# An audio tower on eight cores: the ranking of gathered tiles without its seventeenth values, and casts of places on GpSimd

## The chip, the cores and the metric

The kernel runs on the 8 cores of one Trainium2 chip. Every core runs the same program on its own input order. The time is the device time of the slowest core in microseconds (us). Engines are named as in the profile: PE is the tensor engine (TensorE), PEld its weight loads, DVE is VectorE, ACT is ScalarE, POOL is GpSimd, SP is the queue engine that issues most transfers.

## What is computed

Four sequences of 750 rows of 64 features pass through a tower: a window attention, then four attention layers and their feed-forward layers, added to a running sum `h`. The change touches one of them, the product-key layer (`_L2_ffn_ref`), cut here to what matters:

```python
# P = 2 sides, HEADS = 8, NUM_KEYS = 64, PK_TOPK = FINAL_TOPK = 16
sim = jnp.einsum('pbnhd,pkhd->pbnhk', q, pk_keys)          # 2 sides x 64 scores per token and head
scores, idx = jax.lax.top_k(sim, PK_TOPK)                  # 16 best of each side
index = idx[0][..., :, None] + (idx[1] * NUM_KEYS)[..., None, :]
score = scores[0][..., :, None] + scores[1][..., None, :]  # 16 x 16 pairs
final_scores, pk_idx = jax.lax.top_k(score, FINAL_TOPK)    # 16 best pairs
final_scores = jax.nn.softmax(final_scores, axis=-1)
k = jnp.einsum('bnhk,bnhkd->bnhd', kv_scores, keys_table[ind])
v = jnp.einsum('bnhk,bnhkd->bnhd', kv_scores, values_table[ind])
# then causal attention per head with q, k, v, and an output projection
```

## The kernel before

A core works on two sequences at once through the first layers and then on one sequence (`own_sequence`), of 744 token slots in 6 tiles of 124 (`P`, `NT`). The product-key layer is in that part. Its 8 heads go in 4 pairs (`g` = 0 to 3). For each pair:

- **Ranking.** `side_scores` makes the 64 scores of 2 sides x 2 heads of a tile, `copy_sides` takes them to SBUF, `rank_sides` finds the 16 best of each and the seventeenth (steps 0 to 4: maximum of 8, replace, maximum of 8, replace, and a reduce over what is left). `candidates` on GpSimd adds the 52 pairs that can be among the best 17. `rank_pairs` ranks these in the same five steps. `cut` puts the threshold of a token midway between the sixteenth and the seventeenth pair and centres the best scores on it. The ranking of pair 0 runs alone, in `first_cuts`. That of pair `g` + 1 runs inside the main loop of pair `g`, in `key_pair`, one tile in every 13 of the 96 steps, its steps spread by `SIDE_STEPS` and `PAIR_STEPS`. The order on VectorE is written out by hand; `RankSteps` counts finished steps on a semaphore, and a step of sides or pairs waits for the last one of its own row.
- **Main loop** (`key_pair`, lines 2573 to 2725). Three units (`UNITS`): head 0 with both halves of the tokens, head 1 with the second half. In each step PE computes the scores of 128 pairs of keys (L2624), ScalarE takes the exponential (L2661), VectorE keeps what lies over the cut (L2704) and PE multiplies by the table (L2651). Four buffers of each kind lie between the engines. After a unit VectorE ends it with one product (L2693).
- **Gathered tiles.** Head 1 of tiles 0 to 2 (`GATHERED` = 3) has no unit. Its 16 rows are fetched from memory instead, by an indirect transfer each, into a ring of 8 rows (`gather`, GpSimd, L2316), and weighed and summed by VectorE (`weigh_row`, L2326 and L2329), 48 rows a loop. For these tiles `rank_sides` and `rank_pairs` also note the places of the best values, with `max_index`, as uint32 (`SIDE_AT`, `PAIR_AT`), and turn them into float32 by a cast on VectorE in step 4 (`SIDE_KEY`, `PAIR_PLACE`).
- **Keys.** `pair_keys` (GpSimd) makes the key number of each candidate from `SIDE_KEY`. `mark_picks` (VectorE) marks in a 16 x 52 table which candidate each pick is, by comparing with `PAIR_PLACE`; `marked_keys` (GpSimd) multiplies by the key numbers; `sum_keys` (VectorE) adds up; `whole_keys` (GpSimd) turns the sums into uint32. For pair 0 this runs in `first_scores`, for the others in the attention behind each loop (`softmax_attention` with `following`), where the marks stand at i = 3, 4 and 6 and the sums at i = 7, 8 and 9 of its steps. The first 8 gathers follow there.

`chain` makes an engine wait for its own previous instruction. A block (`Tower.block`) ends with a barrier of all engines (the waits on L454), and GpSimd begins each block by clearing semaphores. `keep` issues matmuls on nothing, to keep PE busy in gaps.

## Time and profile before

| what | us |
|---|---|
| median of the three runs | 1739.67 |
| the three runs | 1747.51, 1717.96, 1739.67 |
| the profiled execution | 1722.28 |
| its span on the slowest core (core 3) | 1720.3 |
| spans of all cores | 1707.2 to 1720.3 |
| PE busy in the span | 1480.4 (86%) |
| DVE busy | 1035.3 (60%), 3487 instructions |
| POOL busy | 379.2 (22%), 542 instructions |

In the span of core 3 the first ranking (`first_cuts`) lies from about 830 to 876 us, `first_scores` from 876 to 891, and the four main loops begin at 891.0, 1040.9, 1186.9 and 1332.3; the attentions that prepare the next pair lie between them. The span runs from the first to the last instruction of a core; the profiled execution's own time lies 2 us above it. Rows of the timeline give start and duration in us, engine, line and operation, tiles and shapes, how many instructions were merged, and in brackets the idle time of the engine before them and what ended it. On VectorE durations overlap with the next instruction's start, so the distance from start to start is what an instruction takes of the engine.

### The profile page before, as it was taken

Reading aid. Unit: us, or ns where it says so; the run is one execution under the profiler, and the core shown is the slowest. Engines: PE = TensorE matmul, PEld = TensorE weight load, DVE = VectorE, ACT = ScalarE, POOL = GpSimd, SP = SyncE. Lnnn points to the kernel's source line nnn. Section 1 sums busy time; section 2 is a strip of 40 time slices with the busy share of each in tenths; the row PEclk is TensorE's granted clock in tenths of the full one; section 3 lists DMA queues with packets and bytes.
Section 4 is the critical chain, followed back from the end, with each engine's and each line's share of the span. In section 5 each row is a group of like instructions: output and inputs, shape, how many; then the busy total and the mean of one; then the engine's idle time right before and its main releaser. Section 6 shows DMA issues by size and latency. Waiting matters only on the chain. (4 is left out here: it accounts for less than half of the span.)

```text
span 1720.3 us, 30268 instructions; the slowest of 8 cores (1707.2 to 1720.3 us)
## 1 busy us (share of the span) xinstructions
PE 1480.4 (86%) x8111; PEld 1020.6 (59%) x8111; DVE 1035.3 (60%) x3487; ACT 692.6 (40%) x1329; POOL 379.2 (22%) x542
## 2 busy tenths in 40 slices
PE   7988999899996788988668988998898998778787
PEld 4656567675576555566554565565565656565655
DVE  5656743555346555334768977977986775443534
ACT  3245452225531255423324544445444553333232
POOL 2100001000011000000248635824743740000200
PEclk9999998999998999888979998999999999998988
DMA  6300000000002300000011212222131211000000
GB/s 173 90 1 1 1 1 1 1 1 1 1 1 69 123 2 2 1 1 1 2 45 45 79 58 69 70 72 66 35 110 30 54 27 57 13 12 13 1 1 3
DMA packets 28795, 57.36 MB, mean 33 GB/s; under 512 B 14648, under 2 KB 18488, under 8 KB 27096
## 3 DMA queue, kind: packets, MB, share of 16 engines
q1 hardware_dynamic: 13272, 42.94, 8.1%
q0 software_dynamic: 15360, 12.49, 3.1%
q8 instruction: 73, 1.20, 0.3%
q14 instruction: 90, 0.74, 0.2%
HBM read 50.36 MB, written 0.10 MB: 29 GB/s over the span
## 5 line engine op out<-in xcount | busy, mean ns | idle before, releaser
L469 PE MATMUL psum<-nothing_bf,ident_bf 124*124 124x248 bf16 x2324 | 306.1, 292 | 68.5 <-PEq L454 52.9
L2651 PE MATMUL psum<-hidden,tables 128*128 128x372 f32 x768 | 316.4, 497 | 27.5 <-issue 14.0
L469 PEld LDWEIGHTS psum<-nothing_bf,ident_bf 124*124 124x124 bf16 x2324 | 279.4, 149 | 87.5 <-issue 83.9
L2316 POOL DMA_INDIRECT gathered_rows<-in_rows,picked_keys x192 | 248.9, 1296 | 96.3 <-issue 41.0
L2661 ACT ACTIVATE hidden<-psum 128x372 f32<-128x372 f32 x384 | 183.1, 481 | 196.7 <-PE psum L2624 147.1
L2624 PE MATMUL psum<-score_parts,pair_of_keys 128*128 128x372 f32 x384 | 236.6, 618 | 7.8 <-PEq L454 7.8
L2704 DVE SCALAR_TENSOR_TENSOR hidden<-psum,hidden 128x372 f32<-128x372 f32 x384 | 202.4, 535 | 37.8 <-ACT hidden L2661 16.5
L2651 PEld LDWEIGHTS psum<-hidden,tables 128*128 128x128 f32 x768 | 132.2, 193 | 106.2 <-issue 77.9
L1030 POOL TENSOR_TENSOR probs_t_of_part<-probs_t_of_part,weights_shared 124x124 f32<-124x124 f32 x48 | 23.5, 495 | 382.9 <-ACT probs_t_of_part L956 369.2
L2624 PEld LDWEIGHTS psum<-score_parts,pair_of_keys 128*128 128x128 f32 x384 | 74.8, 196 | 54.1 <-issue 11.0
L463 ACT ACT_TABLE_LOAD x47 | 60.3, 1283 | 94.5 <-PEq L454 94.4
L1866 ACT ACTIVATE expert_hidden<-psum,weights_sequences 128x496 f32<-128x496 f32 x108 | 66.7, 674 | 45.7 <-PE psum L1804 45.4
L1881 DVE TENSOR_TENSOR expert_hidden<-expert_hidden,psum 128x496 f32<-128x496 f32 x96 | 60.9, 666 | 37.6 <-ACT expert_hidden L1866 31.9
L1372 DVE TENSOR_REDUCE block_maxima<-psum 124x4 f32<-124x496 f32 x96 | 53.7, 604 | 25.8 <-PE psum L1273 18.6
L850 DVE TENSOR_REDUCE neg_max_of_part<-psum 124x1 f32<-124x744 f32 (+4 forms) x66 | 42.7, 648 | 43.1 <-PE psum L773 36.6
L929 ACT ACTIVATE probs<-psum,neg_max_of_part 124x744 f32<-124x744 f32 (+4 forms) x66 | 43.2, 655 | 59.5 <-DVE neg_max_of_part L851 53.0
L1804 PE MATMUL psum<-token_parts,mixture_weight_parts 128*128 128x496 f32 x216 | 63.1, 399 | 2.0 <-PEq L454 2.0
L2329 DVE SCALAR_TENSOR_TENSOR weighed_rows<-gathered_rows,row_weights,weighed_rows 124x128 f32<-124x128 f32 x180 | 61.4, 341 | 0.0
L1804 PEld LDWEIGHTS psum<-token_parts,mixture_weight_parts 128*128 128x128 f32 x216 | 38.6, 188 | 27.1 <-issue 21.2
L2184 POOL MEMSET qt_of_part<- 64x752 f32 x1 | 0.7, 719 | 237.6 <-SPq L454 237.6
L1270 PE MATMUL psum<-head_keys,head_queries 128*124 128x496 f32 (+3 forms) x128 | 42.1, 394 | 11.6 <-DVE head_queries L1396 5.4
L1822 PE MATMUL psum<-expert_hidden,weights_sequences 128*64 128x496 f32 x216 | 51.1, 592 | 0.2 <-DVE expert_hidden L1881 0.2
(577 smaller groups left out, 2571.3 us busy)
## 6 DMA issues: line engine op xcount, KB each, us to landing
tables<-in_tables SPq DMA_DIRECT2D x8, 2048.0 KB, 8.4
windows<-in_x SPq DMA_DIRECT2D x12, 504.0 KB
score_parts<-score_parts SPq DMA_DIRECT2D x48, 93.0 KB
gathered_rows<-in_rows,picked_keys POOLq DMA_INDIRECT x192
layer_weights<-in_layers SPq DMA_DIRECT2D x5, 480.0 KB, 4.3
tables<-in_pack_late SPq DMA_DIRECT2D x1, 1872.0 KB, 7.9
weights_own<-in_pack_own SPq DMA_DIRECT2D x1, 1718.0 KB, 11.0
expert_hidden<-in_mixture SPq DMA_DIRECT2D x1, 1152.0 KB, 12.8
```

The source lines that it names most:

```text
L463: act.preload_act_table(func)
L469: pe.matmul(self.bank(bank)[0:P, 0:2 * P], self.identb[:, :], self.still[:, :], start=True, stop=True)
L1372: dve.tensor_reduce(BM(n)[:, a, 4 * h:4 * h + size[h]], B[0:P, 0:size[h] * P].rearrange("p (b c) -> p b c", c=P), AX.X, ALU.max).then_inc( ...
L1804: last = pe.matmul(U(n), wt, src[:, cols(h)], start=(k == 0), stop=(k == 1))
L1866: act.activation(G(n), U(n), ACT.Gelu, bias=hidden_bias(e, c)).then_inc(s["hidden_act"], 1)
L1881: dve.tensor_tensor(G(n), G(n), B(n // 2), ALU.mult).then_inc(s["hidden_used"], 1)
L2316: pool.indirect_dma_start(row, None, self.dram["rows"], bass.IndirectOffsetOnAxis(ap=self.KEYS[:, i:i + 1], axis=0))\
L2329: ins = dve.scalar_tensor_tensor(total, row, weight, total, ALU.mult, ALU.add)
L2624: pe.matmul(Z(n), self.PICK[:, 128 * (c % 8):128 * (c % 8) + 128], self.SPLIT[:, u, c // 8, 0:width(u)], start=True, stop=True).then_inc(s ...
L2651: pe.matmul(KV(u), self.TABLES[u // 2][:, 128 * c:128 * c + 128], PK(m), start=(c == 0), stop=(c == NC - 1)).then_inc(s["pv_ready"], 1)
L2661: act.activation(E(n), Z(n), ACT.Exp).then_inc(s["exp_ready"], 1)
L2704: dve.scalar_tensor_tensor(PK(n), Z(n), 0.0, E(n), ALU.is_gt, ALU.mult).then_inc(s["picked"], 1)
```

## The change

For the gathered tiles (t < 3):

- In `rank_sides` the seventeenth value is found for head 0 only (groups 0 and 2 of 4), and in step 3 the two sides of head 1 are no longer replaced after their places are noted. The seventeenth column of head 1 in `V16` is set once to the lowest number by a memset in `first_cuts`.
- In `rank_pairs` head 1 is ranked over 50 candidates in place of 52 (the last two use the seventeenth values), and in step 3 it isn't replaced after its places are noted. Step 4 still takes its maximum of 8.
- Both casts of step 4 leave VectorE. `PAIR_PLACE` is cast on GpSimd for all three tiles as the first instruction of the block that makes the keys, and `mark_picks` waits for it; `SIDE_KEY` is cast at the head of `pair_keys`.
- `whole_keys` casts the sums tile by tile, each when its tile is summed, instead of once for all.

The cut of head 1 is used for no unit in these tiles; there it only centres the scores ahead of the exponential, and the weights are divided by their sum.

```diff
@@ -748,10 +748,12 @@
                 @block.gpsimd
                 def _(pool):
                     link = self.chain(pool, s["step_pool"])
+                    link(pool.tensor_copy(self.PAIR_PLACE, self.PAIR_AT))
                     self.pair_keys(pool, link, following)
                     for t in range(GATHERED):
                         self.marked_keys(pool, t)
-                    self.whole_keys(pool, link)
+                    for t in range(GATHERED):
+                        self.whole_keys(pool, link, t)
                     for i in range(RING):
                         self.gather(pool, i)
 
@@ -2219,16 +2221,17 @@
             if t >= 2:
                 dve.wait_ge(s["candidates_ready"], t - 1)
         if step == 4:
-            if t < GATHERED:
-                dve.tensor_copy(self.SIDE_KEY[:, t], self.SIDE_AT[:, t])
-            dve.tensor_reduce(v16[:, :, 16], sides, AX.X, ALU.max).then_inc(s["sides_ranked"], 1)
+            some = slice(0, 4, 2 if t < GATHERED else 1)
+            dve.tensor_reduce(v16[:, some, 16], sides[:, some], AX.X, ALU.max).then_inc(s["sides_ranked"], 1)
             return
         for g in range(4):
             if step % 2 == 0:
                 last = dve.max(v16[:, g, 8 * r:8 * r + 8], sides[:, g])
             else:
                 if t < GATHERED and g % 2:
-                    dve.max_index(self.SIDE_AT[:, t, g // 2, 8 * r:8 * r + 8], v16[:, g, 8 * r:8 * r + 8], sides[:, g])
+                    last = dve.max_index(self.SIDE_AT[:, t, g // 2, 8 * r:8 * r + 8], v16[:, g, 8 * r:8 * r + 8], sides[:, g])
+                    if r:
+                        continue
                 last = dve.match_replace(out=sides[:, g], in_to_replace=v16[:, g, 8 * r:8 * r + 8], in_values=sides[:, g], imm_value=LOWEST)
         last.then_inc(s["rank_steps"], steps.ended("sides"))
 
@@ -2239,15 +2242,17 @@
         steps.wait(dve, "pairs")
         if step == 0:
             dve.wait_ge(s["candidates_ready"], t + 1)
-        if step == 4 and t < GATHERED:
-            dve.tensor_copy(self.PAIR_PLACE[:, t], self.PAIR_AT[:, t])
         for h in range(2):
+            gathered = t < GATHERED and h == 1
+            pairs = cand[:, h, 0:PAIRED - 2] if gathered else cand[:, h, :]
             if step % 2 == 0:
-                last = dve.max(top[:, h, 8 * r:8 * r + 8], cand[:, h, :])
+                last = dve.max(top[:, h, 8 * r:8 * r + 8], pairs)
             else:
-                if t < GATHERED and h:
-                    dve.max_index(self.PAIR_AT[:, t, 8 * r:8 * r + 8], top[:, h, 8 * r:8 * r + 8], cand[:, h, :])
-                last = dve.match_replace(out=cand[:, h, :], in_to_replace=top[:, h, 8 * r:8 * r + 8], in_values=cand[:, h, :], imm_value=LOWEST)
+                if gathered:
+                    last = dve.max_index(self.PAIR_AT[:, t, 8 * r:8 * r + 8], top[:, h, 8 * r:8 * r + 8], pairs)
+                    if r:
+                        continue
+                last = dve.match_replace(out=pairs, in_to_replace=top[:, h, 8 * r:8 * r + 8], in_values=pairs, imm_value=LOWEST)
         if step < 4:
             last.then_inc(s["rank_steps"], steps.ended("pairs"))
         else:
@@ -2275,6 +2280,7 @@
 
     def pair_keys(self, pool, link, g):
 
+        link(pool.tensor_copy(self.SIDE_KEY, self.SIDE_AT))
         a, b = self.SIDE_KEY[:, :, 0, :], self.SIDE_KEY[:, :, 1, :]
         link(pool.tensor_scalar(b, b, float(NK), float(NK * NK * g), ALU.mult, ALU.add))
         at, several = 0, lambda x, n: x.broadcast_to((P, GATHERED, n))
@@ -2291,6 +2297,7 @@
 
     def mark_picks(self, dve, t):
 
+        dve.wait_ge(self.s["step_pool"], 1)
         shape = (P, PICKS, PAIRED)
         dve.tensor_tensor(self.marks(t), self.w("places")[0:P].unsqueeze(1).broadcast_to(shape),
                           self.PAIR_PLACE[:, t].unsqueeze(2).broadcast_to(shape), ALU.is_equal).then_inc(self.s["mask_ready"], 1)
@@ -2305,10 +2312,10 @@
         dve.wait_ge(self.s["prod_ready"], t + 1)
         dve.tensor_reduce(self.KEY_SUM[:, PICKS * t:PICKS * t + PICKS], self.marks(t), AX.X, ALU.add).then_inc(self.s["ranked"], 1)
 
-    def whole_keys(self, pool, link):
-
-        pool.wait_ge(self.s["ranked"], GATHERED)
-        link(pool.tensor_copy(self.KEYS, self.KEY_SUM))
+    def whole_keys(self, pool, link, t):
+
+        pool.wait_ge(self.s["ranked"], t + 1)
+        link(pool.tensor_copy(self.KEYS[:, PICKS * t:PICKS * t + PICKS], self.KEY_SUM[:, PICKS * t:PICKS * t + PICKS]))
 
     def gather(self, pool, i):
 
@@ -2435,6 +2442,7 @@
                 for rows in [q[0:D, :] for q in QM] + [q[D:128, :] for pair in self.AQ for q in pair]:
                     link(pool.memset(rows, 0.0))
                 link(pool.memset(self.PAIR_KEY[:, :, PAIRED - 2:PAIRED], 0.0))
+                link(pool.memset(self.V16[:, :, 1:4:2, 16], LOWEST))
                 for t in range(NT):
                     self.candidates(pool, t)
                     if t == GATHERED:
@@ -2545,9 +2553,12 @@
         with self.block() as block:
             @block.gpsimd
             def _(pool):
+                link = self.chain(pool, self.s["step_pool"])
+                link(pool.tensor_copy(self.PAIR_PLACE, self.PAIR_AT))
                 for t in range(GATHERED):
                     self.marked_keys(pool, t)
-                self.whole_keys(pool, self.chain(pool, self.s["step_pool"]))
+                for t in range(GATHERED):
+                    self.whole_keys(pool, link, t)
 
             @block.tensor
             def _(pe):
```

## Rows read from the trace of the kernel before

**Rows 1.** Busy time by stretch; columns as in its header line; three stages
```profile
core 3: us, PE busy (x) PEld busy (x) DVE busy (x) ACT busy (x) POOL busy (x), PEclk, DMA share, GB/s
832.00:867.50 35.50, 17.93 (x100) 14.12 (x101) 31.04 (x263) 12.21 (x23) 13.86 (x67) 0.78 0.00 1
...
1040.80:1141.30 100.50, 92.53 (x310) 56.60 (x310) 90.15 (x426) 49.00 (x106) 61.98 (x94) 0.95 0.23 64
...
1332.00:1419.00 87.00, 81.73 (x298) 52.84 (x298) 65.15 (x150) 46.17 (x100) 51.80 (x40) 0.99 0.17 40
```

**Rows 2.** Timeline of VectorE in the first ranking: start, duration, engine, line, operation
```profile
834.64 0.07 DVE L2232 MATCH_VALUE_LOAD side_scores<-best_of_side,side_scores 124x8 f32 x1
...
834.83 0.08 DVE L2232 MATCH_VALUE_LOAD side_scores<-best_of_side,side_scores 124x8 f32 x1
...
837.67 0.18 DVE L2223 CAST side_keys<-side_places 124x32 f32<-124x32 uint32 x1
837.76 0.41 DVE L2224 TENSOR_REDUCE best_of_side<-side_scores 124x4 f32<-124x256 f32 x1
...
872.02 0.35 DVE L2351 TENSOR_REDUCE pair_cut<-best_pairs 124x12 f32<-124x192 f32 x1 [0.56 <-ACT best_pairs L2363]
```

**Rows 3.** Timeline of PE at the end of the first ranking's block
```profile
867.70 8.39 PE L469 MATMUL psum<-nothing_bf,ident_bf 124*124 124x248 bf16 x57
```

**Rows 4.** Timeline of VectorE, second loop: the reduces of tiles 2 to 5
```profile
1083.69 0.41 DVE L2224 TENSOR_REDUCE best_of_side<-side_scores 124x4 f32<-124x256 f32 x1
...
1097.66 0.41 DVE L2224 TENSOR_REDUCE best_of_side<-side_scores 124x4 f32<-124x256 f32 x1
...
1110.84 0.41 DVE L2224 TENSOR_REDUCE best_of_side<-side_scores 124x4 f32<-124x256 f32 x1
...
1123.55 0.41 DVE L2224 TENSOR_REDUCE best_of_side<-side_scores 124x4 f32<-124x256 f32 x1
```

**Rows 5.** Waits from 1040 to 1150: total us, times, longest
```profile
DVE best_pairs L2246 <- POOL pair_candidates L2272: 3.5, 5, 1.3
```

**Rows 6.** Timeline of GpSimd, second loop; in brackets its idle time and releaser
```profile
1069.64 1.29 POOL L2316 DMA_INDIRECT gathered_rows<-in_rows,picked_keys  x1 [1.48 <-DVE weighed_rows L2329]
...
1072.52 1.09 POOL L2265 TENSOR_TENSOR pair_candidates<-best_of_side 124x32 f32<-124x32 f32 x5
...
1073.91 0.34 POOL L2272 TENSOR_TENSOR pair_candidates<-best_of_side 124x2 f32<-124x2 f32 x2
...
1084.59 1.40 POOL L2316 DMA_INDIRECT gathered_rows<-in_rows,picked_keys  x1 [1.04 <-DVE weighed_rows L2329]
...
1112.09 1.29 POOL L2316 DMA_INDIRECT gathered_rows<-in_rows,picked_keys  x1 [0.27 <-issue]
```

**Rows 7.** Timeline of the first attention that prepares the next pair of heads
```profile
995.16 1.49 PE L769 MATMUL psum<-picked_kv,attention_queries 128*124 128x512 f32 x4 [1.04 <-PEq L454]
995.59 0.23 POOL L2279 TENSOR_SCALAR side_keys<-side_keys 124x48 f32<-124x48 f32 x1 [15.77 <-POOLq L454]
...
1005.62 1.02 DVE L2295 TENSOR_TENSOR hidden<-weights_own,pair_place_numbers 124x832 f32<-124x832 f32 x1
```

**Rows 8.** Timeline of first_scores: marks, the product behind the copies, sums, cast
```profile
876.39 1.02 DVE L2295 TENSOR_TENSOR hidden<-weights_own,pair_place_numbers 124x832 f32<-124x832 f32 x1 [2.19 <-PEq L454]
...
878.85 5.68 PE L2488 MATMUL psum<-hidden_of_part,key_head_weights 128*128 128x372 f32 x12 [1.66 <-DVE total_parts L2527]
...
882.91 2.54 DVE L2295 TENSOR_TENSOR hidden<-weights_own,pair_place_numbers 124x832 f32<-124x832 f32 x1
...
887.43 2.85 DVE L2306 TENSOR_REDUCE picked_key_numbers<-hidden 124x16 f32<-124x832 f32 x3
890.43 0.22 POOL L2311 CAST picked_keys<-picked_key_numbers 124x48 uint32<-124x48 f32 x1 [2.89 <-DVE picked_key_numbers L2306]
```

**Rows 9.** Busy time by stretch: the first steps of three loops; PEclk is the granted clock
```profile
891.00:905.60 14.60, 14.55 (x43) 9.95 (x43) 10.23 (x49) 5.50 (x12) 11.06 (x9) 0.71 0.65 165
...
1040.80:1055.10 14.30, 13.66 (x43) 9.17 (x43) 11.03 (x51) 6.36 (x15) 3.87 (x3) 0.76 0.44 120
...
1186.90:1198.00 11.10, 10.59 (x43) 7.35 (x43) 10.73 (x52) 6.51 (x15) 3.87 (x3) 1.00 0.56 152
```

## Prediction

> **What bounds the kernel now.** I read the busy time by stage first, to see which engine fills the stages that the change touches; then the vector engine's own sequence in the ranking, to price what is taken out of it; then the distance from tile to tile, to see how much of a removed vector instruction comes off the clock on the wall; then who waits for whom around it.
>
> By stage [rows 1] there are two kinds of ranking. In the first one (`first_cuts`, 832 to 867.5 us) VectorE is busy 31.0 of 35.5 us and the tensor engine 17.9: the ranking alone sets the pace. In the loop of `key_pair` with a ranking in it (1040.8 to 1141.3) PE is busy 92.5 of 100.5 us and VectorE 90.2, and it takes 100.5 us; the last loop, the same 96 steps without a ranking, takes 87.0 us with VectorE at 65.2. So the ranking costs some 13 us of wall a loop, because 96 steps of VectorE with it are longer than 96 steps of PE without it. There are three such loops and one `first_cuts`.
>
> **What goes, per gathered tile.** Three tiles of six are gathered. Each loses on VectorE:
> - two MATCH_REPLACE8 of the sides in step 3 and one of the pairs, each with its value load: from one pair's start to the next start is 0.19 us [rows 2], 3 x 0.19 = 0.57;
> - two casts, one of the sides and one of the pairs, each at 0.09 (837.67 to the reduce [rows 2]): 0.18;
> - half of the seventeenth-value reduce. 256 elements take 0.41 us, 192 elements 0.35 [rows 2], so 64 elements are 0.06 and 128 elements would take about 0.29: 0.12.
>
> Together 0.87 a tile, 2.6 a ranking, 10.4 over four rankings. Two columns less in the pair instructions of head 1 are a few ns each: nothing.
>
> **First ranking.** VectorE hardly waits here, and at its end PE's `keep` starts when the pairs of tile 4 are ranked [rows 3] and closes the block at 876.09. Tiles 0 to 2 lie ahead of that, so all of it moves: -2.6 (2.3 to 2.7; less if a wait on the ranking's own counter stays where the instruction went).
>
> **Three loops.** A natural experiment lies in the trace [rows 4]: from the reduce of tile 2 to that of tile 3 (gathered sides and pairs, and one end of a unit) are 13.97 us; from tile 4 to tile 5 (neither gathered, also one end of a unit) 12.71. The gathered interval has 4 index searches of the sides and 2 of the pairs more, taken at the 0.19 of a MATCH_REPLACE8, and the two casts (0.18): 1.32 us of VectorE work for 1.26 of wall. So 0.9 to 0.95 of a removed microsecond comes off, 2.4 a loop. Against it: GpSimd's candidates. VectorE waits for them in five of six tiles, 3.5 us together [rows 5], and GpSimd reaches them only after a gather that VectorE's weighing releases (idle 1.48 and 1.04 us before it [rows 6]). What is removed before that release carries through; the reduce and the casts behind it (0.12 + 0.18 = 0.30 a tile) lengthen VectorE's wait instead. If all of these are lost, a loop gives 2.6 - 0.9 = 1.7. I take 2.1, between; three loops -6.3 (5.1 to 7.9). When the tiles come sooner, GpSimd is next to be late: its idle before the last gathers of tiles 1 and 2, less the 0.27 that lies between any two gathers, is 2.0 us [rows 6], and has to hold the 1.8 that two tiles save; in tile 4 it has none left (0.27).
>
> **What is added.** In each block that makes the keys GpSimd first casts `PAIR_PLACE` and `mark_picks(0)` waits for it. In the attention GpSimd starts 0.43 us behind PE (995.16 and 995.59 [rows 7]); the mark comes at 1005.62, so the cast has over nine microseconds of cover. The cast of `SIDE_KEY` and its link are two more short steps ahead of `pair_keys`, needed only after that mark: cover of the same size, cost 0; if the cover were gone they would cost about 0.4 each. In `first_scores` there is no cover: the mark is VectorE's first instruction (876.39), and PE waits 1.66 us for the copies behind it [rows 8]. The cost is GpSimd's late start 0.43, plus a cast like the one at 890.43 (0.22), plus 0.15 to hand over (that cast starts 0.15 after the sums end at 890.28): +0.8, once (0.4, if the late start is not there, to 1.0). No row has a cast from uint32 on GpSimd; the bounds are the 0.22 of the other direction and the 0.18 of VectorE's. Three casts of `whole_keys` instead of one: two lie beside VectorE's later sums, the last has 16 columns in place of 48 and lies where the one lay: 0, at best -0.03. The memset of `V16` and the casts ahead of `pair_keys` in the first block lie in GpSimd's idle time: 0.
>
> VectorE and GpSimd do collide: a mark issued at 882.91 while GpSimd ran its product took 2.54 us, where the one at 876.39 took 1.02 [rows 8]. Eight whole-key casts more (12 for 4) could at worst hold VectorE 0.2 each, +1.6 in all. I take 0, as the instructions beside them are a reduce with one input and copies from PSUM.
> The Trainium skill (SBUF — State Buffer, "Who interferes with whom") says that VectorE and GpSimd hold a shared port pair exclusively, that two SBUF inputs on VectorE collide with a GpSimd instruction that reads SBUF, and that a reduce never does. The 2.54 agrees. By that rule the extra casts block no reduce and cost 0, and the sum stays; without it 1.6 would come on top. It also speaks against moving work to GpSimd beside the marks: there the second to issue waits for the whole of the first.
>
> **Sum.** -2.6 - 6.3 + 0.8 = -8.1 us. The ends are -10.2 (2.7 + 7.9 - 0.4) and -4.8 (2.3 + 5.1 - 1.0 - 1.6). The profiled execution took 1722.3 us, 1720.3 of it the span, so it would take 1714.2. The median of the three runs shown is 1739.7, 17.4 above it: the runs fall near 1718 to 1722 or near 1740 to 1748, for a reason the change does not touch. Against the median: 1739.7 - 8.1 = 1731.6.
>
> **Rivals.**
> - *GpSimd's queue takes the loops' gain.* Gathers are 1.56 us apart (1.29 and 0.27), 7.4 fall in a tile (13 steps at 4/7), and the candidates take 1.73 (1072.52 to 1074.25) [rows 6]: 13.3 us in an interval of 14.0. If GpSimd sets the interval, VectorE only waits longer for the candidates. Then the loops give 0 to 1 us each. For it: no idle in tile 4 [rows 6]. Against it: it is idle 2.0 us in tiles 1 and 2, and eight rows of ring let it lag. Time, at about 0.4 a loop: -2.6 - 1.2 + 0.8 = -3.0, 1736.7.
> - *The tensor clock falls (the slower side).* Behind an attention the loop starts on a fragile clock: the first stretch, up to the reduce of tile 0, took 14.6 us at a granted 0.71 in the first loop, 14.3 at 0.76 in the second and 11.1 at 1.00 in the third [rows 9]. So one stretch partly at the lower level costs 3.2. Less VectorE work moves the gaps in front of PE in all seven loops and attentions behind the first ranking. Two new stretches leave -1.7; from three on it is slower than before: 3 x 3.2 - 8.1 = +1.5, 1741.2. For it: two of three loops start below full speed already. Against it: the change leaves the attention's order, and the last loop runs without such a loss.
> - *The same, lost instead.* If the stretches at the lower level of the first two loops vanish, -8.1 - 6.4 = -14.5, 1725.2.
> - *The new wait binds in the attention.* It would need GpSimd over nine microseconds late; nothing shows that.
>
> **How the numbers follow.** Forecast 0.62; GpSimd's queue 0.20; new stretches 0.08; stretches lost 0.07; anything else 0.03. Likeliest 1731.6; its own working range on the median is 1729.5 to 1734.9. The median itself wanders more than the change moves it: the lowest run less 10.2 is 1707.8, the highest less 3 is 1744.5, and I cut both a little, to 1709 and 1743. A measurement of this kernel tells about 2% from no change, 35 us, and no case reaches that alone: only an unlucky draw of the two groups of runs could. Faster 0.04, same 0.93, slower 0.03.
>
> **What would show it.** VectorE loses 96 instructions (12 x 8); in `first_cuts` tile 0's reduce comes at about 837.3 on this clock, and the reduces of tiles 0 to 3 are some 0.9 us closer together; the interval 13.97 becomes about 13.2 while 12.71 stays. PE's product behind the copies in `first_scores` waits 0.8 us longer. If VectorE's wait for the candidates grows from 3.5 us to above 5 in a loop, GpSimd's queue has it. If `mark_picks(0)` shows an idle time ahead of it in the attention, the cover was wrong. If first steps of a loop differ by 3 us, look at the granted clock and nowhere else.

## The result, and the profile after

The changed kernel takes 1713.72 us (median of 20 runs, 1710.40 to 1756.95); the kernel before, run beside it, 1722.84 (20 runs, 1716.41 to 1764.16). The ratio is 0.9952, 95% interval 0.9933 to 0.9971: 8.3 us less, 5 to 12. Comparisons here leave out runs in which the cores of a die were held back by a lower clock. The profiled execution of the changed kernel spans 1712.1 us on its slowest core (core 0), 1701.4 to 1712.1 on all.

The page of the changed kernel, part 1:

```profile
PE 1474.3 (86%) x8111; PEld 1020.8 (60%) x8111; DVE 1026.3 (60%) x3391; ACT 693.7 (41%) x1329; POOL 383.2 (22%) x559
```

VectorE has 96 instructions less (3487 to 3391). Busy time by stretch, with the two loops that answer to those of [rows 1]:

```profile
core 0: us, PE busy (x) PEld busy (x) DVE busy (x) ACT busy (x) POOL busy (x), PEclk, DMA share, GB/s
...
1038.90:1137.50 98.60, 91.05 (x310) 55.60 (x310) 87.45 (x401) 49.03 (x106) 62.05 (x94) 0.97 0.24 65
1330.00:1416.50 86.50, 84.77 (x314) 57.43 (x314) 66.61 (x151) 47.25 (x100) 51.82 (x40) 0.96 0.17 40
```

The slowest core is another one in each execution, so I compared the traces as means over the 8 cores, from instruction to instruction:

| stretch | before | after | change | forecast |
|---|---|---|---|---|
| first ranking, from its first maximum to PE's first product of `first_scores` | 42.62 | 40.16 | -2.5 | -2.6 |
| from there to the first step of the first loop | 15.92 | 16.35 | +0.4 | +0.8 |
| three loops with a ranking | 102.16, 99.37, 99.81 | 101.55, 97.84, 97.78 | -4.2 | -6.3 |
| three attentions and the last loop | 223.22 | 224.13 | +0.9 | 0 |
| behind the last loop, no line changed | 298.20 | 295.37 | -2.8 | 0 |
| up to the first ranking | 828.27 | 828.22 | 0 | 0 |

The sum is -8.2 (the mean span went from 1713.3 to 1705.1), and the forecast's was -8.1. That they agree is luck: only the first row came as it was worked out. The +0.9 of the attentions and the last loop is within what that stretch does anyway (222.0 to 224.6 us in nine of the twelve experiments below). The experiments ask for the other two: what kept 2 us in the loops, and what took 2.8 where nothing was changed.

**The loops.** VectorE's reduces in the second loop, which answer to [rows 4]. The gathered tiles' reduce is the smaller one; it took 0.28 us, I had put it at 0.29:

```profile
1052.65 0.28 DVE L2225 TENSOR_REDUCE best_of_side<-side_scores 124x2 f32<-124x128 f32 x1
...
1066.76 0.28 DVE L2225 TENSOR_REDUCE best_of_side<-side_scores 124x2 f32<-124x128 f32 x1
...
1079.96 0.28 DVE L2225 TENSOR_REDUCE best_of_side<-side_scores 124x2 f32<-124x128 f32 x1
```

The next three follow at 1093.87, 1107.20 and 1120.41. So the intervals from tile 0 to tile 3 are 14.11, 13.20 and 13.91 (14.67, 13.69 and 13.97 before, medians of the cores). The one that I read as a natural experiment, 13.97, became 13.91 and not 13.2. The brackets of the next rows are VectorE's waits for GpSimd's candidates in this loop, of tiles 0 to 3. With the change:

```profile
1058.02 0.33 DVE L2249 MAX8 best_pairs<-pair_candidates 124x8 f32<-124x52 f32 x2 [1.13 <-POOL pair_candidates L2277]
...
1071.29 0.33 DVE L2249 MAX8 best_pairs<-pair_candidates 124x8 f32<-124x52 f32 x2 [0.74 <-POOL pair_candidates L2277]
...
1085.79 0.33 DVE L2249 MAX8 best_pairs<-pair_candidates 124x8 f32<-124x52 f32 x2 [1.32 <-POOL pair_candidates L2277]
...
1098.88 0.33 DVE L2249 MAX8 best_pairs<-pair_candidates 124x8 f32<-124x52 f32 x2 [0.78 <-POOL pair_candidates L2277]
```

With a fifth of 0.32 they come to 4.3 us, against 3.5 in [rows 5]. The kernel before, tiles 1, 2 and 4 (tile 0 waited 1.31, tile 3 0.72):

```profile
1074.36 0.33 DVE L2246 MAX8 best_pairs<-pair_candidates 124x8 f32<-124x52 f32 x2 [0.35 <-POOL pair_candidates L2272]
...
1089.38 0.33 DVE L2246 MAX8 best_pairs<-pair_candidates 124x8 f32<-124x52 f32 x2 [0.97 <-POOL pair_candidates L2272]
...
1115.18 0.33 DVE L2246 MAX8 best_pairs<-pair_candidates 124x8 f32<-124x52 f32 x2 [0.15 <-POOL pair_candidates L2272]
```

The waits that grew most are those of tiles 1 and 2, and GpSimd's idle time before a gather in front of them shrank, from 1.48 and 1.04 [rows 6] to 0.85 and the 0.30 that lies between any two:

```profile
1066.66 1.35 POOL L2323 DMA_INDIRECT gathered_rows<-in_rows,picked_keys  x1 [0.85 <-DVE weighed_rows L2336]
...
1069.64 0.90 POOL L2270 TENSOR_TENSOR pair_candidates<-best_of_side 124x32 f32<-124x32 f32 x5
...
1080.97 1.29 POOL L2323 DMA_INDIRECT gathered_rows<-in_rows,picked_keys  x1 [0.30 <-DVE weighed_rows L2336]
```

Over all three loops and the eight cores these waits grew by 2.1 us, of the 3.6 by which the loops (4.2) fell short of the 7.8 of VectorE's work that was taken out of them.

**`first_scores`.** The mark waits for the cast, as GpSimd starts late in this block; PE's product behind the copies waits 2.35 us where it waited 1.66 [rows 8]:

```profile
874.99 0.22 POOL L2557 CAST pair_place_numbers<-pair_places 124x48 f32<-124x48 uint32 x1 [9.11 <-SPq L454]
```
```profile
875.31 1.02 DVE L2302 TENSOR_TENSOR hidden<-weights_own,pair_place_numbers 124x832 f32<-124x832 f32 x1 [2.69 <-POOL pair_place_numbers L2557]
```
```profile
877.44 3.99 PE L2496 MATMUL psum<-hidden_of_part,key_head_weights 128*128 128x372 f32 x12 [2.35 <-DVE total_parts L2535]
```

In the attention the same cast (993.49, 0.23) lies ten microseconds ahead of the mark, which waits for nothing:

```profile
1003.59 1.03 DVE L2302 TENSOR_TENSOR hidden<-weights_own,pair_place_numbers 124x832 f32<-124x832 f32 x1
```

### The profile page after: what moved, and what is told of

It reads as the page before. It is cut to its first block and busy times, and to the rows that moved or that the text cites. A ratio compares the mean times of both kernels' runs of the same rounds, so it can differ in the third digit from the quotient of the medians.

```text
span 1712.1 us, 30226 instructions; the slowest of 8 cores (1701.4 to 1712.1 us)
## 1 busy us (share of the span) xinstructions
PE 1474.3 (86%) x8111; PEld 1020.8 (60%) x8111; DVE 1026.3 (60%) x3391; ACT 693.7 (41%) x1329; POOL 383.2 (22%) x559
## 5 line engine op out<-in xcount | busy, mean ns | idle before, releaser
L2715 DVE SCALAR_TENSOR_TENSOR hidden<-psum,hidden 128x372 f32<-128x372 f32 x384 | 203.0, 536 | 31.9 <-ACT hidden L2672 25.8
```

The source lines that it names most:

```text
L2715: dve.scalar_tensor_tensor(PK(n), Z(n), 0.0, E(n), ALU.is_gt, ALU.mult).then_inc(s["picked"], 1)
```

## Experiments

Ratios are to the kernel before, run beside each group of experiments. "Mean" is the mean span over the cores and over the compared runs, less that of the kernel before run beside them (1713.8, 1712.3 and 1714.4 us in the three groups); its standard error is 0.7 to 1.7. It is steadier than the slowest core's time. The change itself stands at 0.9952; its mean, 1705.5, is 8.3 below the 1713.8 of the first group. Lengths of stretches and loops come from one profiled execution of each kernel. Edits are shown in part.

### Half of the change each

First the trimming alone: `marks`, keys and casts as before, replacements and seventeenth values as after. Against the changed kernel (the cast of the pairs' places comes back likewise, and GpSimd's casts go):

```diff
         if step == 4:
+            if t < GATHERED:
+                dve.tensor_copy(self.SIDE_KEY[:, t], self.SIDE_AT[:, t])
             some = slice(0, 4, 2 if t < GATHERED else 1)
```

> Only the first half of the change: no seventeenth values and no replacements in the gathered tiles; both casts stay on VectorE and the keys are turned whole at once. VectorE loses 72 instructions. Theory V (a removed microsecond of VectorE comes off where VectorE sets the pace, in part in the loops): first_cuts, from its first maximum to PE's keep, shortens by 1.9 to 2.2 of the 2.5 us that the whole change gave; first_scores stays at 14.8 (the +0.7 of the whole change came from the added cast); each of the three loops gives 0.8 to 1.2. Theory T (the 2.9 us that went behind the last loop, where no line was changed, come from where the program's instructions lie, or from the clock): that stretch moves by some other amount than in the changed kernel. Rival C (the whole gain came from freeing VectorE of the casts): then this kernel is as long as the one before in every stage. Ratio to before: V 0.9965, V with the tail's gain 0.995, C 1.000.

Then the casts alone, against the changed kernel (the replacements come back likewise):

```diff
-            some = slice(0, 4, 2 if t < GATHERED else 1)
-            dve.tensor_reduce(v16[:, some, 16], sides[:, some], AX.X, ALU.max).then_inc(s["sides_ranked"], 1)
+            dve.tensor_reduce(v16[:, :, 16], sides, AX.X, ALU.max).then_inc(s["sides_ranked"], 1)
```

> Only the second half of the change: both casts on GpSimd, the keys turned tile by tile; seventeenth values and replacements as before. VectorE loses 24 instructions. Theory V: first_cuts shortens by 0.3 to 0.5 us, first_scores grows from 14.8 to 15.5, each loop gives 0.1 to 0.3: in sum 0 to -0.8 us. Rival P (a GpSimd instruction beside VectorE holds it): VectorE's sums in the attention become longer than 0.95 us each beside the casts of keys, up to +1.6 in all. Theory T: the stretch behind the last loop moves by an amount that nothing in the code explains. Ratio to before: V 0.9997, P 1.001.

| | ratio | mean | first ranking and `first_scores` | three loops | behind the last loop |
|---|---|---|---|---|---|
| before | | | 58.5 | 301.3 | 298.2 |
| trimming | 0.9986 (0.9943 to 1.0029) | -7.6 | 56.8 | 296.1 | 296.0 |
| casts | 1.0016 (0.9988 to 1.0044) | +0.9 | 58.8 | 302.5 | 298.1 |
| both | 0.9952 | -8.3 | 56.5 | 297.2 | 295.4 |

The trimming is nearly all of it; the casts on GpSimd gain nothing that shows. They shorten the first ranking by 0.4 us (42.2 against 42.6), and `first_scores` takes that back (16.5 against 15.9). The trimming's loops gave more than the 0.8 to 1.2 each that I had expected: 1.1, 2.4 and 1.7 (in the second, four of the eight cores had a short first stretch in the profiled execution, one in that of the kernel before). The ratio of the trimming is looser than its mean: its slowest core lay 12.6 us above the mean of the cores, that of the kernel before 7.7. Rival P (a GpSimd instruction beside VectorE holds it) is out: VectorE's twelve sums of keys take 1016 ns each with the casts of the keys beside them and without, and 1015 in the kernel before (means of the cores).

### GpSimd's order in the loop

GpSimd makes a tile's candidates ahead of the gathers of a step, and one step earlier:

```diff
                 for n in range(N):
+                    t, at = divmod(n, STEP)
+                    if more and t < NT and at == 10:
+                        self.candidates(pool, t)
                     for i in range(weighed(n) + RING, min(TAKEN, weighed(n + 1) + RING)):
                         ...
-                    t, at = divmod(n, STEP)
-                    if more and t < NT and at == 11:
-                        self.candidates(pool, t)
```

On the changed kernel:

> The changed kernel, with one order of GpSimd changed: in the loops the candidates of a tile are made ahead of the gathers of that step, one step earlier (10 in place of 11), so that they do not stand behind a gather that waits for VectorE's weighing. Nothing is left out. Theory Q (GpSimd's queue took back the part of the loops' gain that I had forecast): VectorE's waits for candidates in tiles 1 to 5, 4.1 us a loop in the changed kernel, fall under 1.5, and each of the three loops shortens by 1.5 to 3 us; ratio to before 0.991 to 0.993. Rival E (PE, not VectorE, is what the loop waits for in those intervals): the waits vanish as well, but the loops shorten by under 0.5 us each, and VectorE's time turns up as waits for PE or ScalarE; ratio 0.995. Rival G (gathers come late instead): weigh_row waits for its rows and the loops grow.

On the kernel before:

> The kernel before with the same change of GpSimd's order as the third kernel of this call. Set against that one it shows what the change itself is worth when no candidates are late. Theory Q: the loops of this kernel are longer than those of the third kernel by 2.1 to 2.6 us each (all of the 2.6 us of VectorE's work, less what PE covers). Rival E, or my first reading of the trace was wrong for another reason: they differ by no more than the 1.2 us that lie between the loops of the two kernels as they are. Ratio to before: Q 0.994 to 0.997, E 1.000.

On the changed kernel 0.9929 (0.9908 to 0.9950), mean -14.8; from the first reduce on, each loop is 2.2 us shorter than with the change alone (medians of the cores), as theory Q (GpSimd's queue took back the loops' gain) expected. On the kernel before 0.9943 (0.9914 to 0.9972), mean -10.4: with no line of the change in it, this gains as much as the change does. But the change on top is then worth 4.4 (standard error 1.1), and none of it lies in the loops, where theory Q wanted 2.1 to 2.6 each. Busy time of the second loop from tile 0's reduce to tile 4's, on core 4, with the change:

```profile
core 4: us, PE busy (x) PEld busy (x) DVE busy (x) ACT busy (x) POOL busy (x), PEclk, DMA share, GB/s
1047.70:1060.56 12.86, 12.11 (x46) 7.66 (x44) 12.65 (x66) 7.49 (x17) 10.82 (x17) 1.00 0.16 37
1060.56:1072.93 12.37, 11.75 (x42) 7.38 (x43) 12.37 (x66) 6.53 (x14) 10.32 (x17) 1.00 0.15 36
1072.93:1085.44 12.51, 12.10 (x43) 6.88 (x41) 12.51 (x63) 6.84 (x15) 10.46 (x17) 1.00 0.15 37
1085.44:1099.84 14.40, 11.84 (x43) 7.16 (x42) 12.52 (x62) 6.53 (x14) 12.05 (x18) 1.00 0.15 34
sum 52.14, PE 47.80 PEld 29.07 DVE 50.05 ACT 27.40 POOL 43.66; mean PE 11.95 PEld 7.27 DVE 12.51 ACT 6.85 POOL 10.91
```

The kernel before with the same order, on the same core:

```profile
1047.36:1060.72 13.36, 11.83 (x44) 7.41 (x44) 13.36 (x74) 7.26 (x17) 10.87 (x17) 1.00 0.14 35
1060.72:1074.03 13.31, 12.25 (x43) 7.31 (x44) 13.31 (x74) 6.31 (x14) 11.27 (x17) 1.00 0.17 38
1074.03:1086.94 12.91, 12.32 (x41) 6.78 (x41) 12.91 (x66) 6.83 (x15) 10.69 (x17) 1.00 0.15 36
1086.94:1099.39 12.45, 11.53 (x41) 7.21 (x42) 12.45 (x63) 6.52 (x14) 10.41 (x17) 1.00 0.15 37
sum 52.03, PE 47.92 PEld 28.71 DVE 52.03 ACT 26.93 POOL 43.24; mean PE 11.98 PEld 7.18 DVE 13.01 ACT 6.73 POOL 10.81
```

Here the whole case can be seen, on a core where it is largest. In the second table VectorE is busy every microsecond: it sets the pace. The change takes 2.0 us of VectorE's work out (52.03 to 50.05), the first three intervals shrink by 1.8, and the fourth, in which it removes next to nothing, grows by 1.95. At its end 0.1 us more has gone by. VectorE spent it in one wait:

```profile
1091.50 0.33 DVE L2249 MAX8 best_pairs<-pair_candidates 124x8 f32<-124x52 f32 x2 [1.88 <-POOL pair_candidates L2277]
```

GpSimd, ahead of it, issues one gather behind another; its work for a tile is the 13.3 us of the forecast's rival, and the tiles now come every 12.4 to 12.9. By these figures it falls behind by up to 0.9 a tile, and I take it that the ring's lead hides that for three tiles. On the median of the cores the first three intervals shrink by the same 1.8, the fourth is 13.60 against 12.45 and the fifth 13.12 against 12.67: together they take back 1.6.

### Fewer rows a step

VectorE weighs fewer rows a step, and so GpSimd fetches fewer in a tile, 7.0 for 7.4; the last rows come later in the loop:

```diff
-        weighed = lambda n: min(TAKEN, max(0, n - 3) * 4 // 7)
+        weighed = lambda n: min(TAKEN, max(0, n - 3) * 27 // 50)
```

On the changed kernel with the new order:

> The changed kernel with the candidates ahead of the gathers, as in the third kernel of the first call, and rows taken at 27/50 a step in place of 4/7, so that fewer gathers (7.0 in place of 7.4) fall in a tile. Nothing is left out. In the third kernel the tiles come every 12.4 to 12.9 us, GpSimd's own work for a tile (7.4 gathers 1.56 apart and the candidates) is 13.3, and after three tiles VectorE waits 1.9 us for the candidates of tile 3. Theory Q (GpSimd's queue sets the pace once its order is mended): that wait falls from 1.6 to 1.9 us to under 1, and the three loops together shorten by 1 to 3 us against the third kernel; ratio to before 0.991 to 0.992. Rival E (PE or VectorE sets it): the wait goes but the intervals stay; ratio 0.993. Rival L (rows taken later): the loop's last unit waits for the weighed rows, and a loop grows by up to 2 us.

And the kernel before with both:

> The kernel before with candidates ahead of gathers and rows taken at 27/50 a step: the changed kernel with the same two (third run of the second call) is its partner, and they differ by the change alone. In that one VectorE is busy 12.00 of the 12.00 us from tile 3 to tile 4 and 24.8 of 25.2 from tile 0 to tile 2, and never waits for candidates in the second loop. Theory V (once GpSimd's queue is no longer late, VectorE sets the pace and each removed microsecond comes off): the three intervals of gathered tiles, 37.7 us in the partner, are 39.9 to 40.4 here, and each loop is 2.2 to 2.8 us longer than the partner's; mean of the cores 1696 to 1698, ratio 0.992 to 0.994. Rival E (PE or another engine covers part of it): loops only 1 us or less longer, ratio 0.991.

With the change 0.9895 (0.9837 to 0.9953), mean -23.0; without it 0.9953 (0.9923 to 0.9982), mean -13.7. The wait of 1.88 is gone. From tile 0 to tile 4 on core 4 with the change:

```profile
1080.37:1092.37 12.00, 11.52 (x43) 7.18 (x42) 12.00 (x61) 6.52 (x14) 10.27 (x16) 1.00 0.15 35
sum 49.72, PE 47.24 PEld 29.15 DVE 49.34 ACT 27.36 POOL 41.65; mean PE 11.81 PEld 7.29 DVE 12.34 ACT 6.84 POOL 10.41
```

The loops shortened by more than I expected: from the first reduce on by 3.5, 2.8 and 2.7 us (medians of the cores), where I had 1 to 3 for all three. Of the 2.4 us between these two tables of core 4, VectorE's own busy time, with fewer rows to weigh in these tiles, is 0.7; the rest is wait. Now the change shows in the loops: the three intervals of the gathered tiles are 12.85, 12.37 and 12.50 with it and 13.14, 13.28 and 12.96 without, 1.66 of the 2.05 us of removed VectorE work that lie in them (0.78, 0.87 and 0.40: what falls into each of replacements, casts and smaller reduces, at the forecast's prices). That is 0.8 for 1; in the kernels as they are it was 1.15 (14.67 + 13.69 + 13.96 less 14.10 + 13.16 + 13.91), 0.56 for 1; with only the order mended the next two intervals took nearly all of it. I had expected 2.2 to 2.8 a loop here; whole loops differ by 0.8, 2.1 and 2.2 (means). In the first of the three intervals only 0.29 of 0.78 comes off: VectorE was busy 13.10 of its 13.14 us without the change and is busy 12.47 of 12.85 with it, and 0.25 of the idle time is one wait for ScalarE's exponential:

```profile
1045.10 0.55 DVE L2715 SCALAR_TENSOR_TENSOR hidden<-psum,hidden 128x372 f32<-128x372 f32 x1 [0.25 <-ACT hidden L2672]
```

So there the units' own chain covers the rest, as rival E said for the whole loop; theory V (each removed microsecond of VectorE comes off) holds in the other two intervals. The change was worth 9.3 with the queue relieved (23.0 less 13.7, standard error 2.1) and 4.4 with only the order mended.

### The end of the first ranking

PE's matmuls on nothing at the end of `first_cuts` are asked for 4.5 us in place of 6.5:

```diff
-                self.keep(pe, 6.5, 6)
+                self.keep(pe, 4.5, 6)
```

> The changed kernel with one number changed: the matmuls on nothing at the end of first_cuts, asked for 6.5 us, are asked for 4.5 (42 in place of 60). Nothing is left out. In the changed kernel VectorE's last instruction of that block ends 2.3 us before these matmuls do (1.7 in the kernel before), so they and not the ranking close the block, and 0.6 of the 2.5 us won there were lost. Theory M: the block ends 2.0 to 2.3 us sooner, the time falls by the same; ratio to before 0.994. Rival K (the clock): with less of it the tensor engine comes out of the block at the lower level, its 1.5 to 3 us of work in first_scores takes up to twice as long, and what was won is lost: ratio 0.995 to 0.997.

0.9944 (0.9923 to 0.9965), mean -9.2. VectorE's last instruction of `first_cuts` ends 40.7 us after its first in the kernel before and 38.2 in the two others, on every core; the block ends 1.9, 1.9 and 0.5 us later (42.62, 40.16 and 38.75, means). So PE's matmuls on nothing closed the block, not the ranking, before and after the change. On core 0 of the changed kernel they took 8.53 us for the 60 that are meant to be 6.5:

```profile
865.47 8.53 PE L469 MATMUL psum<-nothing_bf,ident_bf 124*124 124x248 bf16 x60 [11.29 <-DVE best_pairs L2249]
```

With 42 of them 1.4 us came off there, not 2.0 to 2.3, as VectorE is then last on four of the eight cores; what follows up to the loop stayed at 16.4 us. The clock did not take it back. The loss of 0.6 between the ranking and the block's end that I had expected was there on core 2 (the filler ran 0.63 longer, 9.45 us) but not on the mean of the cores. That shows how far one core can be trusted.

### What lies behind the last loop

Memsets of one element on VectorE in the last loop, which has no ranking; 96 on the changed kernel, then 32 (shown) and 64 on the kernel before, 40 on the changed one:

```diff
+                    if not more and n < 32:
+                        dve.memset(self.V16[0:1].rearrange("p a b c -> p (a b c)")[:, n:n + 1], 0.0)
```

> The changed kernel with 96 memsets of one element on VectorE, one in each step of the last loop, which has no ranking and leaves VectorE 22 us idle. Nothing is left out; VectorE again issues as many instructions ahead of the last attention as the kernel before. Behind the last loop no line differs between the kernels, yet the changed kernel takes 295.4 us there on the mean of the cores (36.97 of them up to the next norm's first instruction), the kernel before 298.2 (37.63). Theory T (position: an engine halts some 0.35 us at places that go by the number of instructions ahead, and the change moved these places off the path): the 0.35 us gap moves again, the last attention takes 37.6 or at least another length than 36.97, and the stretch behind the last loop grows by 1 to 3 us; ratio to the changed kernel 1.001 to 1.002. Rival K (the clock, or the time at which the cores come there): attention 36.97 as it was, the stretch 295.4 within 0.6.

> The kernel before, with nothing removed, and 32 memsets of one element on VectorE in the last loop. Theory T (position): VectorE's halt of 0.36 us ahead of a copy, 25.2 us behind the last loop, is found at another instruction, and the stretch up to the next norm is no longer 37.6 us; where the halts fall off the path the stretch behind the last loop falls from 298.2 towards 296 though no work was removed. Rival R (the trimmed ranking itself shortens what follows by some route that I have not seen): 37.6 and 298 as they were, as they are in all three kernels with an untrimmed ranking, and not in the seven with a trimmed one.

> The same with 64 memsets. Theory T: the halt is again at another instruction than with 0 and 32, and the stretch behind the last loop is of a third length between 294.5 and 298.5. Rival R: 37.6 and 298.

> The changed kernel with 40 memsets in the last loop, where 96 took VectorE's halt away from 13.7 us behind that loop and left the length of what follows at 295. Theory T: the halt stands at yet another instruction; the length lies anywhere between 294.5 and 298.5, above 296.5 if it falls on the path. Rival R: 36.97 up to the next norm, 295.4 within 0.6.

Mean over the cores, us behind the last loop:

| VectorE's program | up to the next norm | to the end |
|---|---|---|
| before; with new order; with order and rate | 37.6, 37.6, 37.7 | 298.2, 297.8, 298.8 |
| casts only | 37.4 | 298.1 |
| before + 32; + 64 memsets | 37.3, 37.3 | 295.6, 295.7 |
| after; new order; shorter keep | 37.0, 37.0, 37.0 | 295.4, 296.2, 295.4 |
| trimming only | 37.0 | 296.0 |
| after + 40; + 96 memsets (cores 0 to 3) | 37.0, 37.0 | 295.2, 295.3 |
| after with new order and rate; all together (below) | 37.0, 37.0 | 296.2, 296.5 |

The kernel with 96 memsets came out at 0.9972 (0.9941 to 1.0004), mean -5.0 with a standard error of 1.5, which tells nothing either way; the other three ran once each (1717.98, 1721.92 and 1726.81 us beside a median of 1722.99; in the last, two cores came to the first ranking 13 and 20 us late, ahead of any line in question).

Adding 32 idle instructions to the kernel before made what follows 2.6 us shorter, as much as the change did. So what follows gets shorter without a trimmed ranking too, and rival R (the trimmed ranking shortens it by some route of its own) isn't needed for the last 2.8 us. A part of them can be seen. On core 2 of the kernel before VectorE halts ahead of a copy:

```profile
1432.57 0.15 DVE L851 TENSOR_SCALAR neg_max_of_part<-neg_max_of_part 124x1 f32<-124x1 f32 x1
1433.12 0.28 DVE L858 COPY out_turned<-psum 64x124 f32<-64x124 f32 x1 [0.39 <-issue]
```

With 32 memsets ahead the same two follow each other 0.18 apart:

```profile
1434.04 0.15 DVE L851 TENSOR_SCALAR neg_max_of_part<-neg_max_of_part 124x1 f32<-124x1 f32 x1
1434.22 0.28 DVE L858 COPY out_turned<-psum 64x124 f32<-64x124 f32 x1
```

With the casts alone moved, the halt stands four instructions further on:

```profile
1457.03 0.29 DVE L902 COPY probs_t_of_part<-psum 124x124 f32<-124x124 f32 x1 [0.61 <-DVE h L874]
```

And in the changed kernel it stands 11.5 us earlier, in a place that VectorE can spare, as it waits for PE soon after:

```profile
1416.73 0.15 DVE L853 TENSOR_SCALAR neg_max_of_part<-neg_max_of_part 124x1 f32<-124x1 f32 x1 [0.46 <-DVE neg_max_of_part L852]
```

Theory T (position: the halts lie where the number of instructions ahead puts them) holds for the place of the halt, and for the kernel before also for the length, though 64 memsets did not give the third length that I expected. On the two kernels with the change it missed: 96 and 40 memsets took the halt away from 13.7 us and left the length at 295, which is what the rivals had said. The other 2 us of the 2.8, and the 0.3 by which the next block starts earlier in every kernel with a part of the change, are not traced to an instruction; that halts make them is not shown. At 60 us behind the last loop each core of the kernel with 32 memsets is 0.6 to 0.7 us ahead of the same core of the kernel before; further on the cores differ by several us, and no single place stands out.

### All together

> What looks best together: the trimmed ranking of the change without its casts on GpSimd (these stay on VectorE), candidates ahead of gathers, rows at 27/50 a step, and the shorter wait of the tensor engine at the end of first_cuts. Nothing is left out. If the terms add: before less 7.6 (trimming), less 6.5 (order of GpSimd), less 2.0 (shorter matmuls on nothing), less 1 (rate): some 17 us on the mean of the cores, ratio 0.990; if GpSimd's queue holds all loops at 13 us a tile whatever VectorE does: 12 us, ratio 0.993.

0.9853 (0.9814 to 0.9893), 1696.75 us in the median, mean -25.8: three times what the change gives. It has the trimming with the casts left on VectorE, the new order, fewer rows a step and the shorter matmuls on nothing. It is more than the sum of 17 that I expected, since fewer rows a step gave 8 (23.0 less 14.8) and not 1.

## Why the prediction was wrong

**The time.** The forecast of 1731.6 rests on the step "against the median: 1739.7 - 8.1". That step failed. Two of the three runs shown were high, 1747.5 and 1739.7; of 20 runs the median is 1722.8, and the profiled execution had taken 1722.3. The sum put on that one, 1714.2, was the better number: 1713.7 was measured, well below the working range of 1729.5 to 1734.9. I had seen that the runs fall near 1718 to 1722 or near 1740 to 1748, and took three draws for the place of the middle. The change is measured at -8.3, the sum was -8.1, but that is luck: two of its terms were off, and 2.8 us came from outside it.

**First ranking, -2.6: right.** VectorE's own stretch fell by 2.44 on each core (40.68 to 38.24), the block by 2.46 on the mean.

**`first_scores`, +0.8: right in mechanism**, +0.4 on the mean of the cores; on core 0 PE's product waited 0.69 longer.

**Three loops, -6.3: the term that was mis-sized.** They gave 4.2 (0.6, 1.5 and 2.0). From the first reduce to the loop's end it is nothing, 0.9 and 1.5 in the three (means); the rest, 0.6 a loop, lies ahead of the first reduce, where 0.47 of VectorE's work went and where the clock counts too. The failed step is the natural experiment: "from the reduce of tile 2 to that of tile 3 (gathered sides and pairs ...)". Between these reduces lie tile 2's pairs and tile 3's sides, and tile 3 is not gathered: 0.38 + 0.09 us of VectorE's extra work, not 1.32. The rest of the 1.26 was VectorE waiting for GpSimd, 0.97 there and 0.15 in tile 4's interval. I read the rival's own signature as evidence for the forecast. The kernel before with the queue relieved (new order, fewer rows) gives the two intervals without these waits: 12.96 and 12.40, 0.56 apart. And of the forecast interval, 13.97, the change took 0.06 and not 0.8: only 0.40 us of work left it, and the wait in it grew from 0.97 to 1.32.

**The rival "GpSimd's queue takes the loops' gain" (0.20)** had the mechanism and the right 13.3 us; it was part of the truth, as the loops gave 1.4 each where it said 0.4. Its sign to look for, waits above 5 us, was set too high: in the second loop 4.3 came. In the first loop the waits are 8.8 on the median of the cores, but were 7.5 before (core 3, which I had read, has only 2.8); I had looked only at the second.

**Casts, keys, marks, ports: 0, right.** The mark in the attention waits for nothing and the sums did not lengthen. The Trainium skill (SBUF — State Buffer, "Who interferes with whom") says that a reduce is never held by GpSimd; VectorE's sums of keys agree: 1014 ns on one core before, 1015 after. What was moved off VectorE was worth nothing that shows: the 0.4 won in the first ranking went in `first_scores`, where VectorE had to wait for the cast, and the loops gave none of it.

**The clock.** The first stretch of a loop took 10.5 to 11.0 us on one of eight cores in the second loop before and on two after, on one and one in the third, and 13.5 to 15.1 on the others. Such a stretch is some 3.3 us shorter, which on one core of eight is 0.4 on the mean: neither clock rival came.

**What no step had:** 2.8 us behind the last loop, where the sum had 0. It follows what VectorE ran ahead of that stretch (32 memsets that do nothing give 2.6); what makes it stays open but for 0.36.

## To carry over

Before a difference between two intervals is used as a rate, list which instructions lie between the two marks and take the waits out of it: a wait for another engine that is late looks like one's own work. Where VectorE needs 14 us for a tile and GpSimd 13.3, GpSimd sets the ceiling of every saving on VectorE, and mending its order and its load is worth more (13.7 us here) than the saving (8.3). And a gain of under 3 us in lines that nobody touched should be tested with idle instructions before it is credited to the change.

## Not expected of the hardware

VectorE halts for some 0.36 us now and then, at a place that moves with the number of instructions ahead of it (25.2 us behind the last loop, four instructions further, 13.7 us, or elsewhere, in programs that differ there in nothing). The page of the profile lists a queue of its own for instructions, with 89 transfers after the change and 90 before:

```profile
q14 instruction: 89, 0.73, 0.1%
```

0.73 MB in 89 transfers is 8.2 KB each. The Trainium skill (CRC Debugging, "Comparing the Two Runs") names queue 14 as that of the sequencers' instruction refills. That such a refill is the halt was not tested. Whatever the cause, 32 memsets that do nothing moved 2.6 us, a third of what the change gained.
